# Two row norms of a decoder step moved from VectorE to ScalarE, and the second norm's transpose one slot later

## What was changed

Two norms on ScalarE, shifts on GpSimd, one transpose moved.

ScalarE applies both norms as `scale * x + bias`, with the row's rstd as the scale column and `-mean * rstd` as the bias column, x1 in slot 2 between its two halves of a pair, and x2 at the end of slot 3. GpSimd makes the two bias columns of a norm behind the root, in `scales`. The turn of x2 on TensorE goes from the end of slot 3 to slot 4, behind the turn of x1, and its copy on ScalarE to slot 4, behind the copy of x1. Whoever waited for VectorE's norms waits for ScalarE's. In the tail the norm of the last sequence is on ScalarE too.

```diff
+        xshift = sb("xshift", [P, 2, NT])
...
@@ tensor engine, slot: ahead of the values and the second turn of probabilities
                 if A and g == 4:
                     turn_x1(a)
+                if T and g == 4:
+                    t_chunk(t, 3)
...
-                if T and g == 3:
-                    t_chunk(t, 3)
@@ scalar engine
+            def norm_x1(s):
+                act.wait_ge(g_rstd[0].sem, g_rstd[0].at(s))
+                for t in range(NT):
+                    last = fn(x1[:, t, :], x1[:, t, :], ACT.Identity, scale=rstd[:, 0, t:t + 1], bias=xshift[:, 0, t:t + 1])
+                last.then_inc(a_x1.sem, 1)
+
+            def norm_x2(s):
+                act.wait_ge(g_rstd[1].sem, g_rstd[1].at(s))
+                for t in range(NT):
+                    last = fn(x2[:, s % 2, t, 0:D], x2[:, s % 2, t, 0:D], ACT.Identity, scale=rstd[:, 1, t:t + 1], bias=xshift[:, 1, t:t + 1])
+                last.then_inc(a_x2.sem, 1)
...
+                if A and g == 2:
+                    norm_x1(a)
                 if A and g == 4:
                     copy_x1(a)
+                if T and g == 4:
+                    t_chunk(t, 3)
...
                 if T and g == 3:
-                    t_chunk(t, 3)
+                    norm_x2(t)
...
+                if u == LAST_NORM:
+                    norm_x2(DENSE)
@@ vector engine
-                if T and g == 3:
-                    norm(1, t, x2[:, t % 2, :, 0:D], x2[:, t % 2, :, 0:D], d_x2)
...
-                if A and g == 2:
-                    norm(0, a, x1, x1, d_x1)
...
-                if u == LAST_NORM:
-                    norm(1, DENSE, x2[:, DENSE % 2, :, 0:D], x2[:, DENSE % 2, :, 0:D], d_x2)
@@ gpsimd
+            def scales(n, s):
+                done = (a_x1, a_x2)[n]
+                if s:
+                    pool.wait_ge(done.sem, done.at(s - 1))
+                rsqrt(n, s)
+                pool.wait_ge(g_rstd[n].sem, g_rstd[n].at(s, 1))
+                for t in range(NT):
+                    last = pool.tensor_scalar(xshift[:, n, t:t + 1], mv[:, n, t, 0:1], rstd[:, n, t:t + 1], -1.0, ALU.mult, ALU.mult)
+                last.then_inc(g_rstd[n].sem, 1)
...
                 if A:
-                    rsqrt(0, a)
+                    scales(0, a)
                 if T:
-                    rsqrt(1, t)
+                    scales(1, t)
```

More of the change, by code:

```diff
@@ L311, in decoder_layer @@
         d_z1 = event("d_z1")
-        d_x1 = event("d_x1")
+        a_x1 = event("a_x1")
         g_x1b = event("g_x1b")
@@ L323, in decoder_layer @@
         d_vpe = [event(f"d_vpe{n}") for n in range(7)]
-        g_rstd = [event(f"g_rstd{n}") for n in range(7)]
+        g_rstd = [event(f"g_rstd{n}", 2 if n < 2 else 1) for n in range(7)]
         p_s = event("p_s")
@@ L339, in decoder_layer @@
         d_z2 = event("d_z2")
-        d_x2 = event("d_x2")
+        a_x2 = event("a_x2")
         p_x2T = event("p_x2T")
@@ L649, in turn_x1 @@
                     pe.wait_ge(s_const, 16 * 4)
-                pe.wait_ge(d_x1.sem, d_x1.at(s))
+                pe.wait_ge(a_x1.sem, a_x1.at(s))
                 pe.wait_ge(a_k.sem, a_k.at(s))
@@ L688, in t_chunk @@
                 elif n == 3:
-                    pe.wait_ge(d_x2.sem, d_x2.at(s))
+                    pe.wait_ge(a_x2.sem, a_x2.at(s))
                     turn(N, x2[:, s % 2]).then_inc(p_x2T.sem, 1)
@@ L1703, in send @@
                     pool.wait_ge(d_slots.sem, d_slots.at(s))
-                    pool.wait_ge(d_x2.sem, d_x2.at(s))
+                    pool.wait_ge(a_x2.sem, a_x2.at(s))
                 sent = NT * TOPK * (s // 2) + NT * part
@@ L1721, in add_bo @@
                     pool.wait_ge(d_bo.sem, 2)
-                pool.wait_ge(d_x1.sem, d_x1.at(s))
+                pool.wait_ge(a_x1.sem, a_x1.at(s))
                 if s >= 2:
@@ L1786, in tail @@
                 if u == LAST_NORM - 1:
-                    rsqrt(1, DENSE)
+                    scales(1, DENSE)
                 if 0 <= u - TAIL < TOPK:
```

## What the kernel has to compute

```python
def _layernorm(x, axis=-1, eps=1e-05):
    m = jnp.mean(x, axis=axis, keepdims=True)
    v = jnp.var(x, axis=axis, keepdims=True)
    return (x - m) / jnp.sqrt(v + eps)

x = _layernorm(x + _L0_attn_ref(x, ...))            # WKV: k, v, r projections, scan along the sequences, W_out
x = _layernorm(x + _L0_xattn_ref(x, ctx_768, ...))  # 16 heads of 16, 256 queries, 256 keys, Wo
x = _layernorm(x + _L0_ffn_ref(x, ...))             # 16 experts, top 4 of grouped scores, and a shared one
```

## Baseline

| what | before |
| --- | --- |
| median of 3 runs | 1067.57 us (1066.09 to 1070.94) |
| the profiled execution: its time, its span | 1063.17 us, 1061.3 us |
| PE (TensorE) busy | 970.5 us, 91% |
| DVE (VectorE) busy | 766.3 us, 72% |
| ACT (ScalarE) busy | 685.1 us, 65% |
| POOL (GpSimd) busy | 598.0 us, 56% |
| granted TensorE clock, mean | 0.985 |
| 360 to 480 us, busy: PE, DVE, ACT, POOL | 113.67, 107.82, 86.36, 73.57 us of 120 us |
| chain that ended last | PE 47%, DVE 35%, issue 9%, ACT 4%, POOL 3% |

### One profiled run, no edit

How to read it: one execution, slowest core, us unless ns; L and a number is a source line. 1 busy time by engine, 2 the same in 40 slices (tenths; PEclk the granted TensorE clock), 3 DMA queues, 4 the chain that set the end, 5 groups by cost and what they waited for, 6 DMA issues and landing times.

```text
span 1061.3 us, 21641 instructions
## 1 busy us (share of the span) xinstructions
PE 970.5 (91%) x6502; PEld 750.4 (71%) x6502; DVE 766.3 (72%) x1666; ACT 685.1 (65%) x2182; POOL 598.0 (56%) x651
## 2 busy tenths in 40 slices
PE   4688999999999999998999999888999999999996
PEld 2456667767777677676776777666888888887774
DVE  3478989889889898899988988874532222455687
ACT  1168777867777678686686777875446665566633
POOL 4564276666765667556575673323545555566753
PEclk8889999999999999999999999999999999999998
DMA  9804234343353331113111111022445544788774
GB/s 254 249 24 147 93 118 159 126 140 111 118 189 123 123 120 50 49 43 132 54 55 44 44 40 52 32 74 93 139 124 155 155 149 127 222 275 270 233 235 163
DMA packets 97871, 135.38 MB, mean 128 GB/s; under 512 B 11202, under 2 KB 83553, under 8 KB 97760
## 3 DMA queue, kind: packets, MB, share of 16 engines
q1 hardware_dynamic: 84704, 101.53, 31.1%
q0 software_dynamic: 13056, 32.47, 8.3%
HBM read 61.91 MB, written 76.23 MB: 130 GB/s over the span
## 4 chain that ended last, share of the span: by engine, by line
PE 47%; DVE 35%; issue 9%; ACT 4%; POOL 3%; DMA 1%; SPq 1%; DVEq 0%; POOLq 0%; ACTq 0%
DVE Sc L1338 8%; PE four L849 7%; PE bT L849 6%; PE four L890 6%; DVE nmx L1340 5%; PE bT L594 5%; DVE wkv L1315 4%; PE four L775 4%; PE bO L811 3%; PE bM L740 3%; DVE st L1245 2%; PE bM L587 2%; ACT Sc L1070 2%; PE bU L580 2%; PE bU L681 2%
## 5 line engine op out<-in xcount | busy, mean ns | idle before, releaser
L1070 ACT ACTIVATE Sc<-Sc,nmx 128x256 f32<-128x256 f32 x512 | 253.6, 501 | 6.7 <-DVE nmx L1340 6.7
L1078 ACT ACTIVATE PT<-bT 128x512 f32<-128x512 f32 x256 | 151.6, 592 | 150.1 <-PE bT L594 149.1
L1733 POOL DMA_INDIRECT Yt<-PT,dests x150 | 149.3, 995 | 100.9 <-ACT PT L1149 70.7
L594 PE MATMUL bT<-idn,Sc 128*128 128x128 f32 x1024 | 161.9, 281 | 6.3 <-ACT PT L1078 5.3
L594 PEld LDWEIGHTS bT<-idn,Sc 128*128 128x128 f32 x1024 | 114.5, 141 | 71.8 <-issue 56.9
L1338 DVE TENSOR_SCALAR Sc<-four 128x1024 f32<-128x1024 f32 x128 | 155.0, 1211 | 11.4 <-PE four L775 6.7
L1340 DVE TENSOR_REDUCE nmx<-Sc 128x4 f32<-128x1024 f32 x128 | 156.2, 1220 | 4.4
L1716 POOL DMA_INDIRECT Xs<-x,slots x120 | 124.6, 1038 | 35.2 <-issue 18.3
L1070 ACT ACTIVATION_READ_ACCUMULATOR Sc<-Sc,nmx 128x1 f32 x512 | 99.1, 193 | 0.0
L1653 POOL TENSOR_TENSOR rstd<-vpe,mhalf 128x2 f32<-128x2 f32 x48 | 36.2, 753 | 97.4 <-DVE vpe L1253 97.1
L775 PE MATMUL four<-KT,QT 32*128 32x256 f32 x1024 | 74.9, 402 | 10.1 <-DVE Sc L1338 8.1
(11 more groups left out here) (229 smaller groups left out, 2027.2 us busy)
## 6 DMA issues: line engine op xcount, KB each, us to landing
Xs<-yg SPq DMA_DIRECT2D x16, 1768.0 KB, 7.9
xb<-Xs SPq DMA_DIRECT2D x152, 136.0 KB
yg<-Yt SPq DMA_DIRECT2D x27, 512.0 KB, 5.3
W<-w SPq DMA_DIRECT2D x4, 1152.0 KB, 11.6
xTs<-xT SPq DMA_DIRECT2D x16, 256.0 KB, 3.0
x<-x SPq DMA_DIRECT2D x16, 256.0 KB, 3.0
Base<-stg SPq DMA_DIRECT2D x15, 256.0 KB, 2.1
out<-acc SPq DMA_DIRECT2D x15, 256.0 KB, 4.1
```

The lines of the kernel that those rows point to most:

```text
L594: last = pe.transpose(dst[:, j, t * P:(t + 1) * P], src[:, t, j * P:(j + 1) * P], idn[:, :])
L1070: last = fn(Sc[:, n % 3, m, t, :], Sc[:, n % 3, m, t, :], ACT.Exp, bias=nmx[:, n % 3, m, t:t + 1], accum_out=rs[:, s % 2, t, h:h + 1])
L1078: fn(flat(PT[:, h % RING]), bT[:, :], ACT.Copy).then_inc(a_pt.sem, 1)
L1733: pool.indirect_dma_start(Yt, bass.IndirectOffsetOnAxis(ap=dests[:, i % IDS, b:b + 1], axis=0), y_rows(i)[:, b, :], None, bounds_check=SPA ...
```

## Measured

New time over old: 1.0056, so slower.

The change made the kernel slower by about half a per cent: 1072.60 us against 1066.74 us (medians of 14 runs each), ratio 1.0056, 95% interval 1.0037 to 1.0075.

A forecast was written before the change was run, and what follows sets the result against it. TensorE was taken to set the pace, VectorE's long stretch moving with its second probability turn of slot 4. +0.4 us in each of 14 to 15 steps, about +6 us, gave 1073.5 us, range 1061 to 1081 us.

The forecast's parts named there:

- VectorE's freed time: Repeating step: four tiles, about 1.7 us, leave VectorE without gain, since its long stretch moves with TensorE's second probability turn of slot 4.
- the first norm: On ScalarE in slot 2: free, as its columns are there near 406.3 us and ScalarE would otherwise idle 1.74 us.
- The length of the norm: On ScalarE: two tiles take about 1.0 us, from four calls with scale and bias columns that took 1.93 us.
- The wait in slot 4: TensorE wants the second norm's rows near 412.6 us, ScalarE ends near 413.85 us; next probability turn about 0.4 us later.
- The copy for the router: On ScalarE: comes at 415.9 instead of 412.81 us, costing TensorE a further 0.5 us, absorbed by its 0.88 us wait.
- The sum: Whole kernel: +0.4 us in each of 14 to 15 steps, about +6 us; the tail hardly moves.
- The way to a faster kernel: Second norm nearer 0.8 us, TensorE using VectorE's 1.6 us lead: some 0.4 us a step stay, about 1061 us; faster 0.20.

## Looking back

### Why the kernel became slower, and where the prediction was right

**The main cause, as the runs show it.** The second norm stands on ScalarE behind a stretch of 5.11 us in which ScalarE is never idle, and TensorE must turn the normalised rows in slot 4 before it does the values and the next probabilities. TensorE waits 0.80 us there in every usual step (and 0.49 us for a copy just before), where it waited 0.24 and 0.47 us for VectorE before the change. VectorE's long stretch starts 0.55 us later for it (6.41 instead of 5.86 us behind the last turn of slot 3), and a step is 0.57 us longer. The chain that ended last goes through ScalarE's stretch and the norm to the turn, the values and the next turn of probabilities. With the second norm alone on ScalarE, and its turn in slot 4, a step took 43.17 us, as in the whole change (43.15 us); with the first norm alone there it took 42.51 us (42.57 us before). With the second norm on VectorE behind the clip, and all else as in the change, a step took 42.32 us and the kernel was 0.44% faster than before (1061.91 us).

**That VectorE's freed time would be worth nothing: right.** The prediction took 1.7 us a step off VectorE and gave it no value, since VectorE waits for TensorE's turn of probabilities. VectorE lost 25 us of work over the kernel, and its idle time ahead of that clip grew from 0.17 to 2.16 us in a step.

**That the first norm would be free: right.** It was expected to fit into 1.74 us of idle time of ScalarE. It did: ScalarE waited 0.29 us for GpSimd's columns, worked 1.09 us and idled 0.36 us more. The two operations that make the columns took 0.50 us on GpSimd. Alone, this part of the change measured a ratio of 1.0001.

**The length of the norm: about right.** Two tiles were put at about 1.0 us from the four query copies of 1.93 us and took 1.09 us; a single tile took 594 ns (first norm) and 602 ns (second) in the median. The Trainium skill (ScalarE: Activation LUTs, What ACT_TABLE_LOAD costs) puts an activation at 186 ns plus 0.833 ns an element, and 93 ns more for each column operand. For 256 elements and two columns that is an estimate of 585 ns; the trace agrees, its medians being 9 and 17 ns above it.

**The wait in slot 4: the mechanism was right, its size was too small.** The prediction let TensorE arrive at the turn at 412.6 us and had the next turn of probabilities 0.4 us later. It is 0.55 us later. The norm began where it was expected (2.91 us behind the last turn of slot 3, against 2.90 us) and ended 4.00 us behind that turn, against 3.94 us: 0.06 us of the missing 0.15 us. The other 0.09 us lie between the end of the norm and the start of the values, 0.64 us, where the prediction had 0.55 us for the turn. The prediction left out that the turn of slot 4's probabilities has to wait for ScalarE's copy of slot 3's (0.49 us); this wait is hidden, since the norm ends later still.

**The copy for the router: the term was too large.** The copy of the turned rows on ScalarE comes later than before, and TensorE needs it for the router's matmuls. This was put at a further 0.5 us of TensorE, to be absorbed by the later wait of 0.88 us. It was 0.18 us, and the later wait was 0.69 us. It did not reach the sum: that wait ends with VectorE's stretch.

**The sum.** About 0.4 us a step and 6 us in all was forecast. A usual step grew by 0.57 us, or 7.4 us over 13 steps; the timed ratio of 1.0056 stands for 6.0 us with an interval of 3.9 to 8.0 us. So the forecast of the total is within the interval, while its term per step was a third too small. That the total agrees more closely than the term is partly luck. The measured 1072.6 us stand beside a forecast of 1073.5 us.

**The way to a faster kernel that the prediction named did not open.** It needed a second norm of nearer 0.8 us on ScalarE, and the norm took 1.09 us. About the time that it named for this case, 1061 us, was reached in another way, with the second norm on VectorE behind the clip. Halving ScalarE's share (one tile there, one on VectorE) cut the wait from 0.80 to 0.31 us and started VectorE's stretch 0.49 us sooner, and still a step was only 0.15 us shorter than in the change. The other 0.33 us went to a lengthening of VectorE's stretch: the first two operations of the router, which come 0.49 us sooner, took 0.47 and 0.66 us beside GpSimd's work, where they took 0.64 and 0.19 us after the change. With the second norm on VectorE behind the clip the same two took 0.33 and 0.66 us, and that stretch was 0.23 us longer than before the change; so half of what was gained ahead of it was lost again.

**The turn's place is part of the cause.** Before the change the turn of the second norm's rows (0.44 us) stood ahead of a wait for VectorE's clip and took up part of the time until that clip was done. Moved alone to slot 4, with both norms on VectorE, it left TensorE a wait of 1.37 us for the clip and made the step 43.00 us. In two irregular steps that wait was 2.79 and 2.59 us, the granted clock was 0.66 over the 5 us behind it, and the kernel took 1079.58 us, more than with the whole change. So the change gave up a shadow that the turn had, and swapped the clip's wait for ScalarE's. Only with both waits gone, as with the second norm behind the clip, does the turn in slot 4 pay.

What stays open: why the kernel with one tile of the second norm on each engine is no faster in all than the change (ratios 1.0077 and 1.0056, with intervals that overlap) though its usual step is 0.15 us shorter, and what the first norm's move is worth in the faster order. The second norm wasn't tried at an earlier place of ScalarE's list, though its columns were there 2.3 us before it began. The kernel that was to show what the first norm's move is worth, with both norms on VectorE, the second behind the clip, fell into another loss: 1124.45 us, as the second norm took 4.26 instead of 0.73 us beside GpSimd's work.

### What to carry to other kernels

The busy share of an engine (ScalarE 65%) doesn't say what work costs there; the rows around the new place do. Ask what stands ahead of it in that engine's list since its last idle time, and who waits for its result: with 1.74 us idle ahead the norm was free; at the end of 5.11 us of unbroken work a step was 0.83 us longer than with the same norm on VectorE behind the clip. Split a repeating step at the instructions where the engines meet and compare the parts in every trace; here that showed a shift of 0.55 us in one part beside 0.03 us in the other, where the timed runs of one kernel lie several microseconds apart. Before an instruction that fills its engine's wait is moved, check that it isn't taken out of a wait that stays. And what is gained by starting earlier can be lost to an engine beside it: look at what runs on GpSimd at the new time.

### What the runs showed of the hardware

- A tensor-scalar operation of VectorE from SBUF to SBUF can be held up by GpSimd for many times its length. A pair of 128x256 float32 tiles that takes 0.73 us took 4.26 us when it started 0.26 us behind GpSimd's descriptor work, with four tensor operations of 1.04 to 1.32 us next in GpSimd's list; the longest single tile took 2.93 us, more than twice the longest of those operations. The same pair took 0.73 us when it started 0.30 us ahead of that descriptor work. The Trainium skill (SBUF — State Buffer, Who interferes with whom) tells of a port pair that VectorE's two-port modes and GpSimd share as an exclusive lock, where the later one blocks fully and the order of issue decides. In these two traces the one that came later loses, as the section has it; that one tile was held for longer than any one GpSimd operation suggests that it lost more than one turn here, though no run isolates that.
- Small operations were held up too. A tensor-scalar operation of a 128x32 tile took 0.62 us before the change and 0.64 us after it instead of 0.18 us, and ended 0.03 to 0.04 us behind GpSimd's tile.
- So was a small operation with two inputs in SBUF: 0.66 instead of 0.18 us for a 128x24 tile, until 0.04 us after GpSimd's tile ended. The same section of the Trainium skill states that such an operation contends with a GpSimd operation that reads SBUF; the trace agrees.
- After a wait of 3.19 us, TensorE's granted clock was 0.68 over the next 5.3 us, and 16 matmuls took 1.94 instead of 1.07 us. With the turn alone moved, waits of 2.79 and 2.59 us were each followed by 0.66 over 5 us. The waits of 0.2 to 1.4 us of the other kernels were not followed by this in their usual steps. Between the two it went either way: in the kernel after the change a wait of 1.71 us was followed by eight matmuls in 3.19 us, in the kernel before a wait of 1.93 us at the same place by the same eight in 1.99 us.
